# A selective scan whose diagonals of B come by DMA instead of VectorE, with the scaling of tiles shared out anew

### What does this kernel compute?

```python
delta   = softplus(dt @ w_dt + b_dt)
A       = -exp(A_log)
deltaA  = exp(delta[..., None] * A)
deltaBu = delta[..., None] * Bc[:, :, None, :] * xm[..., None]
def step(h, inp):
    a, b, c = inp
    h = a * h + b
    y = (h * c[:, None, :]).sum(-1)
    return (h, y)
```

### What was edited?

The diagonals come from device memory. Two areas of 128 x 16 x 128 floats there are filled with zeros from SBUF early in the kernel; a DMA writes B of the fourth tile of a group onto the diagonals, element by element (for groups 0 and 1 ahead of the scan, 2048 elements each; for the others in four parts of 512 elements during the group before), and another reads four diagonals, 256 KB, into SBUF every fourth step. All are issued by SyncE. VectorE no longer builds diagonals; it scales the third tile in five turns instead of two, and GpSimd in one instead of two. The identity is no longer put into PSUM for the diagonals.

```diff
+        no_rows = r_du[:, 1, 0:N * P // 2]
...
+        diag_rows = nc.dram_tensor("diag_rows", (2, P * (N * P + 1)), F32, kind="Internal").ap()
+        diag_line = [diag_rows[b:b + 1, 0:P * N * P].rearrange("a (t w) -> (a t) w", w=N * P) for b in range(2)]
+        diag_at = [diag_rows[b:b + 1, :].rearrange("a (t w) -> (a t) w", w=N * P + 1)[:, 0:N * P].rearrange(
+            "t (n q) -> t n q", q=P)[:, :, 0] for b in range(2)]
...
-        POOL_TURNS = (5, 9)
-        DVE_TURNS = (2, 12)
+        POOL_TURNS = (7,)
+        DVE_TURNS = (2, 4, 10, 12, 15)
+        SCATTER_TURNS = (2, 4, 6, 8)
+        FOURS = N // 4
...
+            sp.wait_ge(s_const, 1)
+            for b in range(2):
+                sp.dma_start(diag_line[b].rearrange("t (h w) -> t h w", h=2),
+                             col(no_rows).broadcast_to([P, 2, N * P // 2])).then_inc(s_diag_rows, 16)
+            def scattered_b(g, some):
+                with nc.allow_non_contiguous_dma(reason="a diagonal is written"):
+                    sp.dma_start(diag_at[g % 2][:, some], B_T[:, g * GT + GT - 1, some]).then_inc(s_diag_rows, 16)
+            def diagonals(four):
+                g, k = four // FOURS, four % FOURS
+                if four > 1:
+                    sp.wait_ge(c_dBu, 4 * (four - 1))
+                if k == 0 and g > 1:
+                    sp.wait_ge(s_diag_rows, 16 * (4 + len(SCATTER_TURNS) * (g - 1)))
+                if four > 0:
+                    sp.wait_ge(s_diag, 16 * four)
+                sp.dma_start(diagB[four % 2], diag_line[g % 2][:, k * 4 * P:(k + 1) * 4 * P].rearrange(
+                    "t (s q) -> t s q", q=P)).then_inc(s_diag, 16)
...
             for g in range(NG):
                 sp.wait_ge(m_dt, g + 1)
                 sp.dma_start(c_rows[:, tokens_of(g)], proj[R + N:PR, g % 2]).then_inc(s_c_rows[g % 2], 16)
+                if g == 4:
+                    sp.wait_ge(s_diag_rows, 32)
+                    sp.wait_ge(m_bt, 2)
+                    for ahead in range(2):
+                        scattered_b(ahead, slice(0, N))
+            sp.wait_ge(s_diag_rows, 64)
+            sp.wait_ge(c_uT_ps, 2)
+            diagonals(0)
...
                 if m > 2:
                     sp.wait_ge(c_hC, m - 2)
+                if n % 4 == 0 and m + 4 < STEPS:
+                    diagonals(m // 4 + 1)
+                if 0 < g < NG - 1 and n in SCATTER_TURNS:
+                    k = SCATTER_TURNS.index(n) * 4
+                    scattered_b(g + 1, slice(k, k + 4))
                 sp.dma_start(C_bc[m % 3], c_rows[n:n + 1, tokens_of(g)].broadcast_to([P, G])).then_inc(s_C[m % 3], 16)
...
+            ch.step(pool.memset(no_rows, 0.0))
...
-                    act.wait_ge(c_zero, 1)
+                    act.wait_ge(m_bt, NG)
...
-            def scaled_last(four):
-                g, n = four * 4 // N, four * 4 % N
-                V.tensor_tensor(diagB[four % 2], col(bank[2][:, 0:P]).broadcast_to([P, 4, P]),
-                                col(B_T[:, g * GT + GT - 1, n:n + 4], 2).broadcast_to([P, 4, P]),
-                                ALU.mult).then_inc(c_scaled_last, 1)
...
-                if m % 4 == 1 and m + 3 < STEPS:
-                    scaled_last((m + 3) // 4)
...
-                pe_.wait_ge(c_scaled_last, m // 4 + 1)
+                pe_.wait_ge(s_diag, 16 * (m // 4 + 1))
...
-            pe_.wait_ge(m_bt, NG)
-            tr(bank[2][:, 0:P], ident[:, :], ident[:, :]).then_inc(m_bt_ps, 1)
```

More of the change, by code:

```diff
@@ L380, in hybrid_kernel @@
         m_du = sem("m_du")
-        c_zero = sem("c_zero")
+        s_diag_rows = sem("s_diag_rows")
         c_uT_ps = sem("c_uT_ps")
@@ L384, in hybrid_kernel @@
         c_scaled = sem("c_scaled")
-        c_scaled_last = sem("c_scaled_last")
+        s_diag = sem("s_diag")
         c_by_pool = sem("c_by_pool")
@@ L926, in _ @@
                     act.wait_ge(m_delta, NG - 1)
-                    act.wait_ge(c_zero, 1)
+                    act.wait_ge(m_bt, NG)
                     decayed(0)
-            act.wait_ge(m_bt, NG)
+            act.wait_ge(m_bt, NG + 1)
             for m in range(STEPS):
@@ L1462, in _ @@
                 soft(g - 1)
-            V.memset(decay[:, :, :, 0:G:S], 0.0).then_inc(c_zero, 1)
-            def scaled_last(four):
-                g, n = four * 4 // N, four * 4 % N
-                V.tensor_tensor(diagB[four % 2], col(bank[2][:, 0:P]).broadcast_to([P, 4, P]),
-                                col(B_T[:, g * GT + GT - 1, n:n + 4], 2).broadcast_to([P, 4, P]),
-                                ALU.mult).then_inc(c_scaled_last, 1)
+            V.memset(decay[:, :, :, 0:G:S], 0.0).then_inc(m_bt, 1)
             def scaled_third(m):
@@ L1499, in _ @@
             ch.step(V.tensor_scalar(gate[:, :], rs, 1.0, None, ALU.add))
-            dve.wait_ge(m_bt, NG)
-            dve.wait_ge(m_bt_ps, NG + 1)
+            dve.wait_ge(m_bt, NG + 1)
             ch.link(V.memset(bank[2][:, P:P + DI], 0.0))
-            scaled_last(0)
             for s in range(2):
```

### What did one profiled run look like?

The page is one execution under the profiler, slowest core; times in us unless marked ns, Lnnn a source line. Parts: engine busy times, 40 slices in busy tenths (PEclk is TensorE's granted clock), DMA queues, the critical chain, the costliest instruction groups (busy, mean ns, idle before and its releaser), DMA issues.

```text
span 864.8 us, 14366 instructions
## 1 busy us (share of the span) xinstructions
PE 656.3 (76%) x4571; PEld 537.7 (62%) x4572; DVE 666.0 (77%) x1590; ACT 567.8 (66%) x1208; POOL 455.5 (53%) x317
## 2 busy tenths in 40 slices
PE   2998116874999789999898989999989994128950
PEld 2787006872433378888887978888867773017850
DVE  6884784446987799999999999999987766782530
ACT  1555721342788999999999999999745555612420
POOL 4000005717500099999999999999900000017774
PEclk9999555995999889999999999999999997556985
DMA  8100031321100123333333333333420010113310
GB/s 237 15 0 2 1 98 46 106 68 52 44 1 6 42 61 111 105 115 99 111 98 109 105 108 106 108 100 109 153 57 25 25 36 15 54 51 104 98 52 34
DMA packets 57339, 62.06 MB, mean 72 GB/s; under 512 B 9207, under 2 KB 37818, under 8 KB 57274
## 3 DMA queue, kind: packets, MB, share of 16 engines
q1 hardware_dynamic: 52666, 50.74, 20.2%
q0 software_dynamic: 4608, 10.49, 4.2%
HBM read 50.01 MB, written 11.21 MB: 71 GB/s over the span
## 4 chain that ended last, share of the span: by engine, by line
PE 33%; POOL 24%; issue 21%; DVE 15%; ACT 3%; DMA 2%; DVEq 1%; POOLq 0%; SPq 0%; ACTq 0%
POOL work L663 18%; PE y_ps L2023 3%; DVE work L1132 3%; PE decay_ps L1797 2%; POOL out L688 2%; PE y_ps L1836 2%; PE y_ps L1788 2%; POOL regions L642 2%; PE decay_ps L1880 2%; PE decay_ps L2011 1%; PE decay_ps L1721 1%; PE decay_ps L1969 1%; PE bank L1846 1%; PE y_ps L1712 1%; PE decay_ps L1863 1%
## 5 line engine op out<-in xcount | busy, mean ns | idle before, releaser
L1488 DVE TENSOR_TENSOR_SCAN work<-work,decay_ps 128x1024 f32<-128x1024 f32 x128 | 286.8, 2273 | 6.8 <-PE decay_ps L1926 6.2
L663 POOL TENSOR_TENSOR work<-work,C_bc 128x1024 f32<-128x1024 f32 x86 | 202.6, 2374 | 1.6 <-DVE work L1488 1.6
L914 ACT ACTIVATE work<-regions,Aneg 128x510 f32<-128x510 f32 x256 | 169.6, 713 | 4.8 <-DVE work L1488 3.0
L1939 PE MATMUL y_ps<-ident,work 128*128 128x128 f32 x1024 | 133.4, 273 | 2.3 <-POOL work L663 1.7
L1939 PEld LDWEIGHTS y_ps<-ident,work 128*128 128x128 f32 x1024 | 115.5, 141 | 4.2 <-POOL work L663 3.8
L683 POOL DMA_INDIRECT regions<-both_rows,source x32 | 31.6, 986 | 133.4 <-DVE source L1253 123.9
L663 POOL TENSOR_TENSOR work<-work,win_s 128x1024 f32<-128x1024 f32 x42 | 99.6, 2372 | 1.0 <-DVE work L1488 1.0
L637 POOL DMA_INDIRECT work<-normed_rows,source x32 | 30.8, 964 | 120.7 <-DVE source L1253 111.2
L897 ACT ACTIVATE wfold<-duT,B_T 128x256 f32<-128x256 f32 x176 | 76.7, 499 | 0.1
L897 ACT ACTIVATE dBuT<-duT,B_T 128x256 f32<-128x256 f32 x176 | 76.6, 499 | 0.0
L1920 PE MATMUL decay_ps<-ident,wfold 128*128 128x128 f32 x384 | 55.8, 282 | 16.4 <-ACT wfold L897 15.9
(11 more groups left out here) (339 smaller groups left out, 1469.4 us busy)
## 6 DMA issues: line engine op xcount, KB each, us to landing
C_bc<-routed_out SPq DMA_DIRECT2D x86, 256.0 KB, 3.1
win_s<-routed_out SPq DMA_DIRECT2D x42, 256.0 KB, 3.1
regions<-in_L_ffn_W SPq DMA_DIRECT2D x32, 128.0 KB, 3.4
routed_out<-work SPq DMA_DIRECT2D x13, 192.0 KB, 2.1
X<-in_L_attn_a_input_data SPq DMA_DIRECT2D x4, 512.0 KB, 6.1
normed_rows<-regions SPq DMA_DIRECT2D x1, 2048.0 KB, 8.7
both_rows<-X SPq DMA_DIRECT2D x8, 256.0 KB, 2.3
both_rows<-regions SPq DMA_DIRECT2D x1, 2048.0 KB, 8.7
```

The source lines that it names most:

```text
L663: pool.tensor_tensor(h[:, m % 4], h[:, m % 4], col(C_bc[m % 3]).broadcast_to([P, NB, G]), ALU.mult).then_inc(c_hC, 1)
L914: last = A(o, d, ACT.Exp, scale=Aneg[:, b, n:n + 1])
L1488: V.tensor_tensor_scan(h[:, m % 4].rearrange("p b t -> p (b t)"), decay[:, m % 2].rearrange("p b t -> p (b t)"), decay_ps[:, m % 2].rearra ...
L1939: last = mm(bank[k // 2][:, at:at + P], h[:, m % 4, b, k * P:(k + 1) * P], ident[:, :], start=(n == 0 and at == 0), stop=(n == N - 1), is_ ...
```

### How fast was the old version?

| | us |
|---|---|
| median of 3 runs | 865.88 |
| the profiled execution, its own time | 866.56 |
| its span in the trace | 864.8 |
| first to last scan instruction (L1488) | 304.4 to 624.4 |
| PE / DVE / ACT / POOL busy in the span | 656.3 / 666.0 / 567.8 / 455.5 |

### What was expected?

No engine alone bounds the scan; VectorE, ScalarE and GpSimd are all nearly full. About 0.9 us a group, 7.4 us for eight, less 1 us for queueing leaves 6.4 us of gain: 859.5 us, range 853 to 868.

### Faster or slower?

New time over old: 1.0026, so close to no change.

The changed kernel takes 867.77 us (median of 19 runs, 864.63 to 873.04); the kernel before takes 865.76 us beside it (19 runs, 864.56 to 866.85). The ratio is 1.0026, with a 95% interval of 1.0014 to 1.0038: slower by about a quarter of a per cent, where 859.5 us was forecast. The runs of the changed kernel spread more widely than those of the kernel before, and nothing here shows why. The profiled execution took 870.54 us, above the median, with a span of 868.8 us.

The account below looks back on a forecast made before the run.

Parts of the forecast that it names:

- The engines' gain: In the scan: less work for VectorE, ScalarE and GpSimd shortens a group by about 0.9 us, 7.4 us for eight.
- the smallest of three cuts: Per group of the scan: VectorE 1.3 us less, ScalarE 1.0, GpSimd 0.92; the smallest sets the gain, about 0.9 us.
- the idle would stay: In the scan: the idle of 0.7 to 1 us a group was assumed to stay while the engines' work shrank.
- The cost of the scatters: On SyncE's DMA queue: scatters of 512 four-byte elements should be short, about 11 ns a packet; 1 us for queueing.
- The way to the other side: In the scan: four-byte writes several times slower, rows of C 1 to 2 us late, kernel near 873 us; slower 0.18.
- The start of the scan: Ahead of the scan: transposition of the identity and first build of diagonals go; queueing at the start within the 1 us.

### Why was the prediction wrong?

The forecast was 859.5 us, faster by 6.4 us; the kernel became slower by 2.0 us (867.77 against 865.76). The cause is that rows of C arrive late. GpSimd waits 14.0 us in the scan for rows that stand on SyncE's queue behind scatters (writes of 512 four-byte elements of B onto the diagonals) and reads of diagonals (256 KB each), against no such wait before the change. With only the order of issue turned round, the row of C ahead of the two, the same kernel takes 858.45 us. What the engines gained, 9.7 us, was more than eaten by 11.9 us of delay (867.77 against 855.90 us with neither kind of transfer in the scan). The traces of these two kernels differ by 14.2 us: 10.0 in the scan, 3.1 ahead of it and 1.1 behind it; how the 11.9 us of the medians divide is not shown.

**The engines' gain** was the right mechanism and a little too small. The step said that a group of 16 steps shrinks by the smallest of three cuts, about 0.9 us, and eight groups by 7.4 us. Without the new transfers in the scan a group takes 39.0 us in place of 40.2, and the kernel 855.90 in place of 865.56 us. The cut of ScalarE's work was nearly the 1.0 us of the forecast (in 40 us before it was busy 39.19 us, so 39.4 us in a group of 40.2; after, 39.47 of 40, so 38.5 us in a group of 39.0, 0.9 us less). The assumption that failed was that the idle would stay: ScalarE's fell from 0.8 to 0.5 us a group. VectorE's stayed: by the same working from 39.33 and 39.28 us in 40, VectorE, the fullest engine, lost 1.2 us a group and was idle for 0.7 us before and after. So the group shrank by VectorE's cut and not by the smallest; whether VectorE set the pace is not shown. The scan's share of the 9.7 us is 8.7 us (308.5 in place of 317.2 us from the second scan instruction to the end of the last); the rest lies outside it.

**The cost of the scatters** is the step that failed. The prediction read about 11 ns for a small packet from the loading of weights into SBUF early in the kernel, called a scatter short on that ground and allowed 1 us for all queueing. The price of a packet was right: in the scan 342 four-byte packets ran in a quarter of a microsecond on 16 engines, about 10 ns each. But it said nothing of the transfer. A scatter takes 3.5 us from issue to landing, and in one late turn the DMA engines stood almost still for 1.5 us between the scatter's packets and those of the row behind it. With the reads left out, the scatters cost 4.7 us (860.58 against 855.90); with the scatters left out, the reads cost 1.2 us; together they cost 11.9 us.

The sum of single prices was wrong because a row has time to spare, and a delay costs nothing until that is used up. A row is issued when GpSimd has finished the step three back. In most turns its next two multiplications leave 4.7 us from there, where the prediction took 5 (in a turn next to GpSimd's scaling it is about 5.6). On average over the second to the seventh of the eight groups, the row lands 3.2 us after that moment in the kernel before, 4.0 us with a read alone ahead of it, 4.9 us with a scatter alone and 6.0 us with both. The delays nearly add, 0.8 and 1.7 us singly and 2.8 together. But one read stays inside the 4.7 us, one scatter just passes them, and both pass them by 1.3 us. About 0.9 of the 2.8 us is the time that SyncE takes to issue: the row goes out 0.9 us later behind a read and a scatter, and 0.4 us later behind either alone. The rest is a later landing: in the two turns where both stood ahead, the rows took 5.0 and 4.5 us on average, up to 7.1, and 11.2 us of the waits arose there (of 14.8 us counted row by row).

The Trainium skill, "DMA: Bandwidth & Descriptors", section "Queues, rings and completion order", says that each DMA engine consumes the descriptors of a queue in ring order. The traces fit this: a row issued alone lands in 3.2 us, one issued behind a read and a scatter in 6.1. The order alone does not account for the 1.5 us in which the engines did almost nothing. The same page, section "Specifications", says that transfers under 512 bytes are done as read-modify-write; no run here shows whether that is why a scatter is slow to land.

**The way to the other side** foresaw the lateness, rows of C late twice in each of six groups and GpSimd without room to catch up, and priced it at 873 us. It was given a chance of 0.18. The lateness is what happened, at 867.77 us; the reason given for it, four-byte writes several times slower, is not what the packets show (about 10 ns). The time was less than 873 us because the engines' gain was larger and because about 4 us of the 14 us of waits were made good: the scan was 10 us longer than without the transfers (318.5 against 308.5 us). Without the transfers GpSimd waits 4.0 us for TensorE instead, and these waits are gone where the rows are late. The condition could have been read from the profile: GpSimd was busy for 38.92 of 40 us, so a wait of it could hardly be hidden.

**The start of the scan** cost nothing. The transfers ahead of it delayed no other: from the start of the last copy of B to the second scan instruction 6.26 us pass in both traces.

What stays open is why a row's packets start so late behind a scatter. In one late turn the 16 DMA engines had run nearly all of the scatter's packets and stood almost still before the row's began, so there, by the trace, they were not busy with packets while the row was held up; what held it is not shown. All transfers here were issued by SyncE on one queue; a second one was not tried.

### What carries over to other kernels?

Before you move work from a busy engine to a DMA queue, list what else stands on that queue and how much time each transfer has to spare. A small transfer can delay the one behind it by far more than its bytes suggest: here 2 KB in single elements delayed a row by 1.7 us, 256 KB in long rows by 0.8. Such delays nearly add, and cost nothing until the spare time is used up. Issue the transfer with the least time to spare first, and do not put two others ahead of it in the same turn: here the order of three statements was worth 9.3 us of 868. A median of landing times (3.4 us after 3.1) does not show this; look at the waits of the engine that uses the data, and at the rows of each turn apart.

### What did the runs show that was not expected?

A transfer of 2 KB in 512 single elements takes 3.5 us to land (2.8 us with the reads of diagonals left out, 2.6 with the reads and the scatters in different turns), while 256 KB of diagonals in rows of 2 KB take 2.9 us. The four-byte packets themselves took only about 10 ns each, and the DMA engines stood almost still for 1.5 us before the row behind them began. The costs in time did not add up, 1.2 us for the reads, 4.7 for the scatters, 11.9 for both, although the delays of single rows nearly did. And a group shrank by 1.2 us, as much as VectorE's work, where the smallest of the three forecast cuts of engines' work was about 0.9 us.
